# Layer 1's attention: the pair bias is added by VectorE on the way out of PSUM

## The diff under test

In layer 1 the bias `r_k` no longer goes through TensorE. TensorE puts maxima and scores into banks 2 and 3; VectorE adds `r_k`, broadcast over four heads, as it copies each bank into `probs` (`dve_bias`, new), and ScalarE takes the exponential of `probs` in place. Banks 2 and 3 are free after the addition. TensorE does the exact scores of a unit ahead of the product with the values of the unit before. The table `r_q` gets half the mask (-2^99), so the small instruction behind the maxima is gone. GpSimd builds the pair bias as the first step of an odd unit, ahead of the steps of the stage before and of the cast; it may overwrite the table once the addition of two tiles before is done.

```diff
 def pe_scores_for_exp(self, u):
     c.take(2, 3)
-    if self.mask:
-        for j in range(2):
-            t.matmul(c.banks[2 + j].rearrange("p (h q) -> p h q", h=4), c.ident,
-                     self.r_k[b % 2][:, None, :].to_broadcast([P, 4, P]), start=True, stop=False, skip_group_check=True)
     t.wait_ge(*self.maxed.at(u + 1))
...
-    c.freed[2] = c.freed[3] = self.exped.at(u + 1)
+    c.freed[2] = c.freed[3] = self.biased.at(2 * u + 2) if self.mask else self.exped.at(u + 1)
 def pe(self):
...
             if u < units:
                 self.pe_scores_for_max(u)
+            if self.mask and 1 <= u <= units:
+                self.pe_scores_for_exp(u - 1)
             if 2 <= u <= units + 1:
                 self.pe_times_v(u - 2)
-            if 1 <= u <= units:
+            if not self.mask and 1 <= u <= units:
                 self.pe_scores_for_exp(u - 1)
 def act_exp(self, u):
...
         for j in range(2):
-            a.activation(self.probs[u % 2][:, j].rearrange("p h q -> p (h q)"), c.banks[2 + j],
+            probs = self.probs[u % 2][:, j].rearrange("p h q -> p (h q)")
+            if self.mask:
+                a.wait_ge(*self.biased.at(2 * u + j + 1))
+            a.activation(probs, probs if self.mask else c.banks[2 + j],
                          ACT.Exp, scale=self.scale).then_inc(*(self.exped if j else c.astep).up())
 def dve_max(self, u):
...
-        if self.mask:
-            v.wait_ge(*c.vstep.now())
-            v.tensor_scalar(self.maxes[u % 2], self.maxes[u % 2], -BIG / 2, None, ALU.max).then_inc(*self.maxed.up())
+def dve_bias(self, u):
+    c, v, b = self.c, self.c.nc.vector, u // 2
+    v.wait_ge(*self.shifted.at(u + 1))
+    if u >= 2:
+        v.wait_ge(*self.weighed.at(u - 1))
+    for j in range(2):
+        v.tensor_tensor(self.probs[u % 2][:, j], c.banks[2 + j].rearrange("p (h q) -> p h q", h=4),
+                        self.r_k[b % 2][:, None, :].to_broadcast([P, 4, P]), ALU.add).then_inc(*self.biased.up())
 def dve(self):
...
             if u < units:
                 self.dve_max(u)
+            if self.mask and 1 <= u <= units:
+                self.dve_bias(u - 1)
             if 2 <= u <= units + 1 and u % 2 == 1:
                 self.dve_normalize(u // 2 - 1)
 def pool_pair(self, b):
...
         if b >= 2:
-            g.wait_ge(*self.shifted.at(2 * (b - 2) + 2))
-        for n, dst in enumerate((self.r_q[i], self.r_k[i])):
-            g.tensor_scalar(self.neg, self.keep[i][n], BIG, -BIG, ALU.mult, ALU.add).then_inc(*c.gstep.up())
+            g.wait_ge(*self.biased.at(4 * (b - 2) + 4))
+        for n, (dst, big) in enumerate(((self.r_q[i], BIG / 2), (self.r_k[i], BIG))):
+            g.tensor_scalar(self.neg, self.keep[i][n], big, -big, ALU.mult, ALU.add).then_inc(*c.gstep.up())
 def pool(self):
...
         for u in range(units + 8):
+            if self.mask and u < units and u % 2 == 1 and u // 2 + 1 < B:
+                self.pool_pair(u // 2 + 1)
             for k in self.tail_steps(u):
                 self.tail.tail_pool(k, self.group, B)
...
             for x in self.behind[u]:
                 self.pool_project(x)
-            if self.mask and u < units and u % 2 == 1 and u // 2 + 1 < B:
-                self.pool_pair(u // 2 + 1)
```

More of the change, by code:

```diff
@@ L343, in __init__ @@
             self.pair_biased = sig("pair_bias")
+            self.biased = sig("scores_with_pair_bias")
         self.order_projections()
@@ L445, in pe_scores_for_exp @@
                 t.matmul(c.banks[2 + j][:, i * P:(i + 1) * P], self.maxes[u % 2][:, j, i:i + 1].to_broadcast([P, P]), c.neg_ident,
-                         start=not self.mask and i == 0, stop=False, skip_group_check=True)
+                         start=i == 0, stop=False, skip_group_check=True)
         for j in range(2):
@@ L535, in act_exp @@
         c, a = self.c, self.c.nc.scalar
-        a.wait_ge(*self.shifted.at(u + 1))
-        if u >= 2:
-            a.wait_ge(*self.weighed.at(u - 1))
+        if not self.mask:
+            a.wait_ge(*self.shifted.at(u + 1))
+            if u >= 2:
+                a.wait_ge(*self.weighed.at(u - 1))
         for j in range(2):
-            a.activation(self.probs[u % 2][:, j].rearrange("p h q -> p (h q)"), c.banks[2 + j],
+            probs = self.probs[u % 2][:, j].rearrange("p h q -> p (h q)")
+            if self.mask:
+                a.wait_ge(*self.biased.at(2 * u + j + 1))
+            a.activation(probs, probs if self.mask else c.banks[2 + j],
                          ACT.Exp, scale=self.scale).then_inc(*(self.exped if j else c.astep).up())
@@ L586, in dve_max @@
         for j in range(2):
-            last = j == 1 and not self.mask
             v.tensor_reduce(self.maxes[u % 2][:, j, :], c.banks[j].rearrange("p (h k) -> p h k", h=4),
-                            AX.X, ALU.max).then_inc(*(self.maxed if last else c.vstep).up())
-        if self.mask:
-            v.wait_ge(*c.vstep.now())
-            v.tensor_scalar(self.maxes[u % 2], self.maxes[u % 2], -BIG / 2, None, ALU.max).then_inc(*self.maxed.up())
+                            AX.X, ALU.max).then_inc(*(self.maxed if j else c.vstep).up())
+    def dve_bias(self, u):
+        c, v, b = self.c, self.c.nc.vector, u // 2
+        v.wait_ge(*self.shifted.at(u + 1))
+        if u >= 2:
+            v.wait_ge(*self.weighed.at(u - 1))
+        for j in range(2):
+            v.tensor_tensor(self.probs[u % 2][:, j], c.banks[2 + j].rearrange("p (h q) -> p h q", h=4),
+                            self.r_k[b % 2][:, None, :].to_broadcast([P, 4, P]), ALU.add).then_inc(*self.biased.up())
     def dve_normalize(self, b):
```

## What the kernel has to compute

```python
scores = jnp.einsum('bhqd,bhkd->bhqk', Q, K)
scores = (scores + relative_time) * scale
scores = jnp.where(attn_mask[:, None, :, :], scores, -jnp.inf)
attn = jnp.nan_to_num(jax.nn.softmax(scores, axis=-1), nan=0.0)
out = jnp.einsum('bhqk,bhkd->bhqd', attn, V)
```

## Baseline

| | us |
|---|---|
| median of 3 runs | 2475.01 (2474.53 to 2482.79) |
| the profiled execution | 2474.15 |
| its span in the trace | 2472.9 |
| busy: PE, DVE, ACT, POOL | 2158.3, 1209.8, 731.7, 509.2 |
| mean granted clock of TensorE, share of full speed | 0.934 |

### Profiler output for the unedited kernel

One profiled execution on the slowest core, in us unless ns is written; L12 is line 12 of the kernel. 1 busy time (PEld: TensorE's weight loads), 2 busy tenths in 40 slices (PEclk: granted clock), 3 DMA queues, 4 the chain that ended last, 5 costly groups with the idle time before them and its releaser, 6 DMA issues.

```text
span 2472.9 us, 39357 instructions
## 1 busy us (share of the span) xinstructions
PE 2158.3 (87%) x15753; PEld 1564.9 (63%) x15753; DVE 1209.8 (49%) x2673; ACT 731.7 (30%) x1465; POOL 509.2 (21%) x737
## 2 busy tenths in 40 slices
PE   6898899776888799997698799998997999998887
PEld 3555788533445799994355245576875677775587
DVE  3564122243344322224556787767751454445576
ACT  3432111222121111112243333322223334332553
POOL 3222100252222400004421222220000000000365
PEclk9998899888899799998799899998998999999888
DMA  2003677310101429992110111174311000000000
GB/s 90 2 2 135 255 284 282 103 28 6 37 9 60 166 83 331 330 334 75 31 36 2 51 69 68 69 276 175 111 34 69 1 1 1 1 18 1 3 16 18
DMA packets 63997, 226.36 MB, mean 92 GB/s; under 512 B 13877, under 2 KB 38981, under 8 KB 48841
## 3 DMA queue, kind: packets, MB, share of 16 engines
q1 hardware_dynamic: 59208, 211.27, 24.1%
q0 software_dynamic: 4608, 12.59, 1.6%
HBM read 182.40 MB, written 41.43 MB: 91 GB/s over the span
## 4 chain that ended last, share of the span: by engine, by line
PE 76%; DVE 9%; issue 6%; POOL 5%; ACT 3%; DMA 2%; SPq 0%; DVEq 0%; POOLq 0%; ACTq 0%
PE bank L1214 13%; PE bank L1228 6%; PE bank L848 5%; PE bank L1725 5%; PE bank L1783 4%; PE bank L1672 4%; PE bank L472 4%; PE bank L449 3%; PE bank L137 3%; PE bank L405 3%; PE bank L906 2%; PE bank L916 2%; PE bank L841 2%; PE bank L2171 2%; PE bank L445 2%
## 5 line engine op out<-in xcount | busy, mean ns | idle before, releaser
L1214 PE MATMUL bank<-block_T,expert_w 128*128 128x128 f32 (+1 forms) x2352 | 280.5, 278 | 1.7 <-issue 1.6
L1214 PEld LDWEIGHTS bank<-block_T,expert_w 128*128 128x128 f32 (+1 forms) x2352 | 271.6, 189 | 14.8 <-issue 9.3
L1392 DVE TENSOR_TENSOR hidden<-silu,bank 128x256 f32<-128x256 f32 x202 | 78.7, 390 | 293.6 <-ACT silu L1282 293.6
L154 POOL TENSOR_SCALAR ln_var_eps<-ln_mean_var 128x1 f32<-128x1 f32 x128 | 31.5, 246 | 918.3 <-DVE ln_mean_var L149 917.9
L540 ACT ACTIVATE probsT<-bank 128x512 f32<-128x512 f32 x192 | 104.2, 595 | 364.6 <-PE bank L449 364.3
L1282 ACT ACTIVATE silu<-bank 128x256 f32<-128x256 f32 x202 | 72.4, 358 | 417.7 <-PE bank L1214 417.7
L588 DVE TENSOR_REDUCE row_max<-bank 128x4 bf16<-128x512 f32 x192 | 123.0, 682 | 121.2 <-PE bank L427 119.2
L182 DVE SCALAR_TENSOR_TENSOR x_residual<-bank,gates,x_residual 128x256 f32<-128x256 f32 x80 | 38.7, 484 | 269.7 <-PE bank L483 154.7
L1465 POOL DMA_INDIRECT gathered<-sorted_y,pos_int x48 | 48.4, 1008 | 492.0 <-DMA sorted_y<-block_out 480.3
L137 PE MATMUL bank<-identity,x_normed 128*128 128x128 f32 x256 | 56.0, 307 | 99.7 <-DVE x_normed L162 89.8
L1228 PE MATMUL bank<-expert_w,hidden 128*128 128x256 f32 (+1 forms) x588 | 141.6, 383 | 0.0
(11 more groups left out here) (281 smaller groups left out, 4162.1 us busy)
## 6 DMA issues: line engine op xcount, KB each, us to landing
expert_w<-in_L_experts SPq DMA_DIRECT2D x39, 1536.0 KB, 9.0
expert_w<-in_L_experts SPq DMA_DIRECT2D x23, 2176.0 KB, 9.1
combine_exp_rows<-slot_logits SPq DMA_DIRECT2D x16, 1024.0 KB, 3.8
expert_w<-in_expert_w SPq DMA_DIRECT2D x11, 1024.0 KB, 6.8
dispatch<-combine_exp_rows SPq DMA_DIRECT2D x10, 1024.0 KB, 4.8
block_rows<-sorted_x SPq DMA_DIRECT2D x62, 128.0 KB, 8.7
sorted_y<-block_out SPq DMA_DIRECT2D x62, 128.0 KB, 8.9
slot_logits<-combine_exp_rows SPq DMA_DIRECT2D x6, 1024.0 KB, 4.9
```

Of the source, the lines that this page charges most:

```text
L1214: mm = t.matmul(c.banks[o][0:m, at:at + P], w[:, col:col + m], x_in[:, k, :], start=k == 0, stop=k == KD - 1)
```

## Forecast, written ahead of the run

TensorE bound most of the span, stalling in layer 1's attention for GpSimd's bias behind casts. Gains 10.7 + 53.7 + 0.8 + 3.9 = 69.1, so 2475.01 - 69 = 2406 us; range 2384 to 2440.

## Measured

Run time went down by 3.0%.

The changed kernel took 2405.2 us (median of 4 runs, 2404.02 to 2406.7), the one before 2477.29 on the same chip: a ratio of 0.9701, 95% interval 0.9689 to 0.9714, so 3.0% faster. The profiled execution took 2404.12 us with a span of 2402.9.

A forecast was written before the change was run, and what follows sets the result against it.

The forecast's parts named there:

- the loop through GpSimd: Plain tile after the change: output update, normalisation power, next bias, then scores and values; 10.45 us where it was 12.28.
- Seven tiles with projections: Tiles of units 10 to 23 in layer 1's attention: 87.0 us where they took 140.70, gain 53.7.
- Ten units with the tail: First ten units of layer 1's attention, mixed with steps of the stage before: 89.4 us for 100.06, gain 10.7.
- the walk: Adding step lengths along the engine queues: with steps of the stage before, odd units 8.76 us, even ones 7.55.
- Plain tiles: Three tiles without projections: 3 x (10.45 + 1.58) = 36.1 us, gain 0.8; 1.58 is the clock charge for idling.
- End: Last part of layer 1's attention, 27.84 us before: 5.46 us of matmuls go, one slow stretch is added, gain 3.9.
- Addition: VectorE's two new 128x512 additions a unit: 0.68 us each, 1.36 a unit, priced from a similar multiply.
- 1: TensorE's clock stays at 2.4 GHz over 2.3 us of idling: gain 84.9, 2390 us; chance 0.20.
- 2: TensorE's clock stays at 1.2 GHz through the stage: gain 14, 2461 us; chance 0.08.
- 3: Stalls move: the cast behind the bias holds residual and power; five stalls of 8.4 stay: gain 27, 2448; chance 0.08.
- 4: GpSimd's casts hold VectorE's apply through the shared port: gain 58, 2417 us; chance 0.04.
- 5: Slower: VectorE's additions bound; 1.76 us each eats the whole gain, 3.36 each gives 2577 us; chance 0.05.

The follow-up runs named there:

- the order alone: Kernel before, with only GpSimd's pair bias moved to the first step of an odd unit: 2427.63 us, ratio 0.9789.
- the additions alone: Changed kernel with GpSimd's pair bias put back last in an odd unit, behind the cast: 2451.2 us, ratio 0.9884.
- the kernel with the idle time filled: Changed kernel with two more, overwritten matmuls on TensorE ahead of the wait for the bias in five tiles: 2401.67 us, ratio 0.9681.
- the doubled ones: Changed kernel with VectorE doing each addition twice, the second over the first: 2440.66 us, ratio 0.984.
- the kernel with the bias ahead of the power: Changed kernel with GpSimd's pair bias built three tiles ahead, before the normalisation power: 2394.16 us, ratio 0.9654.

## Review

### Why the prediction was right, and where it was not

The time was right (2406 for 2405.2), and so was the mechanism in the main: the stalls behind the casts went, and the loop through GpSimd set the pace. That the time agrees to 1 us is luck: two differences of some 6 us cancel in it. The stage gained 74.9 where the sum said 69.1. And the sum was taken from a median of three runs, 2475.01, that was low: beside the experiments it was about 2481. By terms:

- **Seven tiles with projections.** Predicted 87.0, measured 87.50. Five tiles were to take 12.27 and took 12.39 to 12.40; the one of units 16 and 17 12.03 and took 11.99; the first 13.6 and took 13.52. The stalls were the order on GpSimd: with the order alone these tiles took 107.15 us for 140.70, and with the additions alone 121.79.
- **Ten units with the tail.** Predicted 89.4, measured 86.26: this term was 3.1 too dear. Units with both walks to themselves came out as walked: 8.53 us for an odd one (8.76), 9.08 and 9.12 for even ones with a slow stretch (7.55 + 1.58 = 9.13). The step that failed is the one that let the lighter first units and the query projections cancel: the first four units took 30.17 against 35.78 by the walk, units 4 and 5 21.88 against 17.89, so 1.6 too little was taken off; unit 9, at 7.48, gave another 1.3. Nearly all of the 3.1 is within what the clock does from run to run: the kernel with the idle time filled took 89.06 there. And that the stalls that go outweigh VectorE's longer queue is shown: the order alone gained 18.8, and the rest of the change, the additions with it, took 5.0 of that back.
- **Plain tiles.** Predicted 36.1, measured 33.04. The loop of 10.45 through GpSimd is right (10.46 and 10.48), and two experiments show it is the limit. The step that failed is the charge of 1.58 on every tile that idles 2.3 us: of these three tiles only one paid it. So this term was 3 too dear.
- **End.** Predicted 23.96, measured 23.76.
- **Addition.** Taken at 0.68, measured 0.681 at the median of 64 (1.29 for two that follow each other); the nearest row, a multiply of the same size out of a bank, was the right guide. The exponential from SBUF takes 1.23 for two pieces, 1.08 from a bank before, and is hidden.
- **Half the mask.** Free, and alone worth nothing that can be measured.

On the rivals. **1**, the clock stays up: no, it stood at 0.82, 0.85 and 0.86 in three of the stretches. **2**, low throughout: no, 0.98 and 1.00 in others (and its price of 4.4 us a tile should be 3.46 + 1.13 = 4.59 by its own terms, so 2464 for 2461). **3**, the stalls move: no wait for the bias is longer than 2.5 us. **4**, casts hold up VectorE's apply by the port: L162 took 0.40 us at the median of 28 in the stage, 0.61 at most, so there is nothing to explain. Only one apply ran while a cast did (at 533.24, 0.38 us), so the time holds no such price, and whether a cast can hold up an apply these runs do not show. **5**, the additions bound: not at 0.68, though with the tail the kernel that has them is some 5 us slower than the one with the order alone. Its break-even of 1.76 us counts every microsecond of a dearer addition as lost; of the doubled ones only three quarters came through. VectorE's room to spare, on which the expectation for the seven tiles went, was the wrong measure the other way: additions cost before VectorE is full, since copies and tail steps queue behind them. By that slope (35.5 us for 1.45 a unit) the gain of 72 to 76 would be eaten at 2.1 to 2.2 us each, an extrapolation that no run tried.

Two margins of the walk deserve a word. The cast behind the bias was to have 1 us to spare: with the order alone one wait of 5.3 us appeared, in a unit with the tail, at no cost that the total shows; the changed kernel's list has none. And VectorE's longer queue in the tail, which the walk counted as 7.6 to 8.8 us a unit, held the largest saving of these experiments: 26.0 us against the kernel with the bias ahead of the power, 22.8 against the changed one.

### What to carry to other kernels

Before removing work from the busiest engine, list what each in-order queue holds behind a wait: here moving independent work ahead of a cast's wait gave, alone, two thirds of all that was won. Then write the loop as a path through every queue, since the one longer than the busiest engine's own sum is the next limit, and cut it where two unrelated steps share a queue (bias and power, transpose and scores). Slack of an engine is how long its next reader can wait, not the span less its busy time.

### What the runs showed of the chip

Equal idle times did not give equal clocks. In the changed kernel TensorE idled 2.26 us ahead of 676.19 and 2.25 ahead of 686.67. The first tile ran at a granted clock of 1.00 throughout. In the second the shift by the maxima was still at full speed and the scores behind it were not:

```profile
687.53 0.62 PE L445 MATMUL bank<-minus_identity,row_max 128*128 128x128 bf16 x8
...
688.09 1.92 PE L449 MATMUL bank<-queries_of_one_head,keys_T 64*128 64x512 f32 x4
...
689.94 1.08 PE L472 MATMUL bank<-probsT,values_of_two_heads 128*32 128x128 f32 x16
```

The scores took 1.92 us for 1.13 and the product with the values 1.08 for 0.64, so the engine was at 1.2 GHz there (granted clock 0.53 from 688.09 to 691.00). The tile at 698.77, again after 2.25 us, started with L426 at 1.03 for 0.60, low from its first instruction. Of the five tiles that followed an idle time of 2.25 to 2.46 us three had such a stretch; with the idle time filled none did. What picks them these runs do not show. So the price is an average (1.4 to 1.6 us in three tiles, some 0.9 each over the five), and no single tile's could be foretold. The Trainium skill (TensorE: Matmul & The Clock Gate, HAM oscillation) tells of another case, a kernel whose matmul groups are shorter than the waits between them and which starts every round at the low clock. Here the groups of some 8 us are longer than the waits of 2.3, and three rounds of five had a stretch at it.
